# A two-layer graph network on one core: target numbers compared with a PSUM column, broadcast over the group, in place of two scalars

## The edit

Both places that make `onehotT` change in the same way. Before, one instruction `tensor_scalar` takes the 126x1024 integers of `dst_all`, subtracts the group's `base_f`, a scalar for each partition, and compares with `node_pass`, another one. Now a small `tensor_scalar` on 126x1 adds `base_f` to `node_pass` and writes the sum, the node number that each row stands for, to a column of PSUM (`node_at`, one of two columns in turn, in a bank that holds other small data of DVE). A drain follows, and then one `tensor_tensor` compares `dst_all` with that column, broadcast over the 1024 columns. The small instruction and the drain stand ahead of the waits that the large one has.

```diff
--- before.py
+++ after.py
@@ -395,6 +395,7 @@
     zeros = sb("zeros", [1, 512], BF16)
     score = sb("score", [P, HEADS0, CHUNK_TILES])
     iota_pass = k["bank"][3][:, 0:WIN]
+    node_at = [k["bank"][3][0:KWIN, 64 + u:65 + u] for u in range(2)]
     ex_ps = k["bank"][3][:, P:P + HEADS0 * CHUNK_TILES].rearrange("p (h t) -> p h t", h=HEADS0)
 
     edge_change = sb("edge_change", [P, RUN + 1])
@@ -825,10 +826,13 @@
 
             def scores_onehot(u, v, group):
 
+                dve.tensor_scalar(node_at[u], k["node_pass"][0:KWIN, :], k["base_f"][0:KWIN, bass.DynSlice(group, 1)],
+                                  None, ALU.add)
+                dve.drain()
                 dve.wait_ge(dst_in[u], 16 * (v + 1))
                 dve.wait_ge(scores_added, 2 * v + u + 1)
-                dve.tensor_scalar(onehotT[u], dst_all[u][0:KWIN, :], k["base_f"][0:KWIN, bass.DynSlice(group, 1)],
-                                  k["node_pass"][0:KWIN, :], ALU.subtract, ALU.is_equal).then_inc(onehotT_made, 1)
+                dve.tensor_tensor(out=onehotT[u], in0=dst_all[u][0:KWIN, :], in1=node_at[u].to_broadcast([KWIN, GP]),
+                                  op=ALU.is_equal).then_inc(onehotT_made, 1)
                 dve.drain().then_inc(dst_used, 1)
 
             def scores_so_far(s):
@@ -1095,6 +1099,7 @@
     message = [tiles3(part(GP)) for _ in range(2)]
     idx = k["idx1"]
     alpha = k["bank"][1][:, P:P + GROUP * HEADS1]
+    node_at = [k["bank"][1][0:KWIN, 64 + u:65 + u] for u in range(2)]
     edge_w = part(GROUPS1 * GROUP)
     assert cut[0] <= RING_COLS - NODE_ROWS
     GW = GROUP * WIN
@@ -1278,10 +1283,12 @@
             dve.wait_ge(edge_w_in, 16)
 
             def make_onehot(i, n, j):
+                dve.tensor_scalar(node_at[j % 2], k["node_pass"][0:KWIN, :], k["base_f"][0:KWIN, bass.DynSlice(i, 1)], None, ALU.add)
+                dve.drain()
                 dve.wait_ge(dst_in[j % 2], 8 * n + 16 - 8 * (j % 2))
                 dve.wait_ge(q_spread, n + 1)
-                dve.tensor_scalar(onehotT[j % 2], dst_all[j % 2][0:KWIN, :], k["base_f"][0:KWIN, bass.DynSlice(i, 1)],
-                                  k["node_pass"][0:KWIN, :], ALU.subtract, ALU.is_equal).then_inc(onehotT_made, 1)
+                dve.tensor_tensor(out=onehotT[j % 2], in0=dst_all[j % 2][0:KWIN, :], in1=node_at[j % 2].to_broadcast([KWIN, GP]),
+                                  op=ALU.is_equal).then_inc(onehotT_made, 1)
                 dve.tensor_tensor(out=onehot[j], in0=iota_pass.unsqueeze(1).to_broadcast([P, GROUP, WIN]),
                                   in1=k["drel"][:, bass.DynSlice(i * GROUP, GROUP)].unsqueeze(2)
                                   .to_broadcast([P, GROUP, WIN]), op=ALU.is_equal)
```

## The computation

```python
# layer 0
alpha = (x_i * att_src).sum(-1) + (x_j * att_dst).sum(-1) + (ef * att_edge).sum(-1)   # x_i = xl[dst], x_j = xl[src]
alpha = leaky_relu(alpha, 0.2)
e = exp(alpha - segment_max(alpha, dst)[dst])
alpha = e / (segment_sum(e, dst)[dst] + 1e-16)
out = segment_sum(x_j * alpha[..., None], dst)          # then bias, residual, layernorm, elu
# layer 1
alpha = sum(q[dst] * w * k[src], axis=-1) / sqrt(16) * cutoff
out = segment_sum(alpha[..., None] * v[src], dst)       # then residual, layernorm
```

## The kernel as it stood

| | |
|---|---|
| median of three runs | 4326.51 us (4320.23 to 4332.97) |
| the profiled execution | 4316.78 us, its span 4315.1 us |
| busy share of the span | POOL 73%, DVE 55%, PE 45%, ACT 6% |
| POOL's two groups of gathers | 1549.8 us (layer 0) and 1471.9 + 93.6 us (layer 1) |

### Its profile

One profiled execution on the slowest core, in us unless ns is written; L12 is line 12 of the kernel. 1 busy time (PEld: TensorE's weight loads), 2 busy tenths in 40 slices (PEclk: granted clock), 3 DMA queues, 4 the chain that ended last, 5 costly groups with the idle time before them and its releaser, 6 DMA issues. The chain is left out here.

```text
span 4315.1 us, 47211 instructions
## 1 busy us (share of the span) xinstructions
PE 1933.3 (45%) x10950; PEld 1609.6 (37%) x10950; DVE 2364.4 (55%) x4386; ACT 257.6 (6%) x621; POOL 3153.3 (73%) x3287
## 2 busy tenths in 40 slices
PE   3244445454344454554434444444444444444443
PEld 2133333343333333333334444434434434444443
DVE  2244455544444455444556666666656666666665
ACT  1011111010111110001100000000000000000002
POOL 5777777777777777777357777777777777777774
PEclk6667777766667776766755555555555555555555
DMA  8344454444444554544266666666676666666663
GB/s 195 94 110 125 136 136 129 133 124 131 115 113 129 136 137 126 134 122 124 51 204 205 212 203 212 207 207 203 212 230 210 209 210 203 213 210 206 206 211 106
DMA packets 363574, 709.40 MB, mean 164 GB/s; under 512 B 129032, under 2 KB 205368, under 8 KB 363272
## 3 DMA queue, kind: packets, MB, share of 16 engines
q0 software_dynamic: 130384, 326.81, 28.7%
q1 hardware_dynamic: 204456, 357.98, 25.9%
q10 hardware_dynamic: 28688, 24.16, 1.8%
HBM read 681.70 MB, written 26.97 MB: 164 GB/s over the span
## 5 line engine op out<-in xcount | busy, mean ns | idle before, releaser
L535 POOL DMA_INDIRECT ring<-x_table,idx x1612 | 1549.8, 961 | 521.0 <-issue 476.6
L1193 POOL DMA_INDIRECT ring<-kv_table,den_cols x1520 | 1471.9, 968 | 476.5 <-issue 441.6
L1235 PE MATMUL psum<-work,ring 128*128 128x42 f32 x3232 | 734.8, 420 | 420.2 <-DVE sumT L1316 227.3
L1235 PEld LDWEIGHTS psum<-work,ring 128*128 128x128 f32 x3232 | 704.5, 330 | 473.3 <-DVE sumT L1316 253.5
L1293 DVE TENSOR_TENSOR psum<-psum,ring 128x1024 f32<-128x1024 f32 x202 | 249.0, 1233 | 641.4 <-POOLq L1207 639.1
L1227 PE MATMUL psum<-ring,work 126*128 126x128 bf16 x1616 | 206.6, 308 | 730.5 <-DVE ring L1296 712.7
L636 PE MATMUL psum<-work 128*42 128x132 f32 x3232 | 448.8, 298 | 131.0 <-DVE work L930 130.8
L636 PEld LDWEIGHTS psum<-work 128*42 128x42 f32 x3232 | 382.6, 128 | 175.4 <-DVE work L930 156.3
L1227 PEld LDWEIGHTS psum<-ring,work 126*128 126x128 bf16 x1616 | 156.0, 139 | 758.4 <-issue 381.8
L857 DVE TENSOR_TENSOR score<-score,ring 128x384 f32<-128x384 f32 x17 | 13.8, 814 | 624.4 <-POOLq L541 611.1
L1296 DVE TENSOR_TENSOR ring<-psum,ring 128x1024 f32<-128x1024 f32 x202 | 247.4, 1225 | 23.9 <-issue 16.4
(11 more groups left out here) (197 smaller groups left out, 2035.3 us busy)
## 6 DMA issues: line engine op xcount, KB each, us to landing
dst_all<-dst_row_dram SPq DMA_DIRECT2D x406, 512.0 KB, 5.2
ring<-ea_dram SPq DMA_DIRECT2D x202, 512.0 KB, 4.2
ring<-x_table,idx POOLq DMA_INDIRECT x1612
ring<-kv_table,den_cols POOLq DMA_INDIRECT x1520, 3.3
ea_pair<-ea_turned_dram SPq DMA_DIRECT2D x102, 128.0 KB
kv_table<-work ACTq DMA_DIRECT2D x17, 512.0 KB, 3.1
q_table<-work ACTq DMA_DIRECT2D x17, 384.0 KB, 2.9
ring<-q_table SPq DMA_DIRECT2D x202, 31.5 KB
```

Of the source, the lines that this page charges most:

```text
L535: pool.indirect_dma_start(x_rows[:, h * CHUNK_TILES + t, :], None, k["x_table"], bass.IndirectOffsetOnAxis(idx[h][:, t:t + 1], 0))\
L1193: pool.indirect_dma_start(kv[j][:, t, :], None, k["kv_table"], bass.IndirectOffsetOnAxis(index[:, tile:tile + 1], 0))\
L1235: last = pe.matmul(sum_ps[j % 2], message[j % 2][:, t, :], onehot[j][:, t, :], start=t == 0, stop=t == GROUP - 1)
```

## Expected

POOL's own gather pace was taken to bound both layers. Removing 53.4 us of POOL's delay, less 5 us coming back, gave 48.4 us gain; from the 4326.5 us median that is 4278 us, range 4254 to 4304.

## Timing with the edit

Change in run time: -0.97%.

The changed kernel takes 4288.44 us (median of six runs, 4281.30 to 4291.45), the kernel before, run beside it, 4329.0 (4320.23 to 4333.57): a ratio of 0.9903, with an interval of 0.989 to 0.9915. The gain of 40.6 us was forecast as 48.4, and the time lies in the range given. The profiled execution took 4281.30 us, its span is 4279.6, so that 35.5 us are to be accounted for between the two traces.

The account below looks back on a forecast made before the run.

Parts of the forecast that it names:

- That the old form holds POOL and line 1307's kind of operands doesn't: Both layers: the old comparison delays POOL's gathers, one SBUF and one PSUM input doesn't; 53.4 us over 406 comparisons go.
- two scalars: Lines 830 and 1283: the form blamed for POOL's delay, two scalars and a stream from SBUF to SBUF, 0.13 us each.
- Layer 1's term, 36.8 us: Layer 1's 1616 gathers: all their time above the 0.946 us median, 36.8 us, counted as removed by the change.
- What comes back, 5 us: Layer 1: POOL, no longer held, waits more for landings; 5 us taken, between nothing and 18 us.
- half comes back: Rival: half of layer 1's delay returns as landing waits, 18 us, giving 4291 to 4297 us; chance 0.09.
- Hidden in layer 1: Layer 1: DVE's added 0.64 us a group costs nothing, as DVE waits 639.1 us for POOL, 3.3 us each time.
- the 480 worked out: Layer 1: DVE's wait before the products was to shrink from 639 to about 480 us.
- Layer 0's term, 16.6 us for line 830: Layer 0: of 28.1 us gather delay, 16.6 us is put down to line 830's comparison and counted as removed.
- 11.5 us stay: Layer 0: first 14 gathers of chunks 1 to 16, beside the softmax maxima, keep their 11.5 us of delay.
- So this is hidden too: Layer 0: DVE's added 7.7 us a chunk costs nothing, being within the tightest margin found, 17.3 us.
- The 17.3 us of margin: Layer 0: time from the second layernorm's statistics ending to the 85th gather, which needs them; the tightest margin found.
- The 329 us of the whole-length rule: Rival: each of 406 old comparisons holds POOL for its whole 0.81 us; 329 us go, time 3998; chance 0.01.

Follow-up runs that it names:

- e3: The changed kernel with the column of node numbers in SBUF instead of PSUM: 1.0151 of the kernel before, 4382.34 us.
- e5: The changed kernel with a 128x1 memset and a drain ahead of each chunk's softmax maxima: 0.9873 of the kernel before, 4264.87 us.
- e2: The change in layer 0 alone, layer 1 with the old comparison: 0.9992 of the kernel before, 4312.03 us.
- e9: e5 with the old comparison in the last chunk but one of layer 0: 0.9884 of the kernel before, 4263.46 us.
- e10: e5 with layer 1's columns made ahead and a memset and drain in place of the small instruction: 0.9886 of the kernel before, 4264.49 us.
- e4: The changed kernel with the column in SBUF, used as the one scalar of a tensor_scalar comparison: 1.009 of the kernel before, 4357.76 us.
- e7: The changed kernel with columns made ahead in both layers and the maxima started later by a memset: 0.9883 of the kernel before, 4270.59 us.

## Review

### Why the prediction was right, and what in it was wrong

- **That the old form holds POOL and line 1307's kind of operands doesn't**: shown. 0 of 202 new comparisons of layer 1 hold a gather and 1 of 204 of layer 0; moving the column alone from PSUM to SBUF brings the delay back (e3). The words "two scalars" in that step were too narrow: one scalar and two SBUF tensors hold it as well.
- **Layer 1's term, 36.8 us**: measured 37.8 by POOL's busy time (1565.5 to 1527.7) and 37.9 by the stretch.
- **What comes back, 5 us**: nothing did. The landing waits fell by 3.9 us (23.0 to 19.1); those at the fifth gather alone stayed (14.4 and 14.2). The rival "half comes back" falls with it.
- **"Hidden in layer 1"**: held; DVE's wait went from 639.1 to 449.4, near the 480 worked out.
- **Layer 0's term, 16.6 us for line 830**: the gathers outside the first 14 gained 14.0. The comparisons' own delay (16.3 us by the gathers beside them) went in full; what is missing came up at lines 841 and 844, which make `edge_change` from SBUF to SBUF: gathers held there lose 3.1 us now, 0.7 before.
- **"11.5 us stay" of the maxima's delay**: this step failed. It took the overlap of the maxima and the gathers as given, but it hangs on 0.08 us of their start. The delay became 22 (233.41 less 211.5), and e5 shows that a later start takes it away.
- **"So this is hidden too" of layer 0's DVE time**: this step failed in one place. The 17.3 us of margin were read at the 85th gather of a full chunk. The last chunk has only 76 gathers, and there `finish` of the chunk before must be past DVE some 9 us ahead of the last gather's end; it was 11.0 ahead before and is 0.5 now. Across the other runs the next scan follows some 13 us behind the end of that DVE work as soon as it is later than that. It cost 7.5 us; e2 shows it with layer 0's part alone, e9 takes it back with one chunk.
- **The 329 us of the whole-length rule**: here the length of a comparison was read as its price. The rows show holds that last to the comparison's end (last section), while comparisons that start just ahead of the next gather, 1.1 to 1.3 us behind the start of one, cost next to nothing. So 54 us in place of 329 don't speak against a hold for the whole instruction; the price hangs on where in a gather it begins.

From the 48.4 us forecast: 5 us of give-back that didn't come, 1.1 more in layer 1 and 1.6 at head and tail, less 13.1 in layer 0 and 7.5 between the layers: 35.5, which is the difference of the two profiled executions. Between the medians it is 40.6. That the time fell into the range is owed to layer 1's term, which came in full. Of layer 0's 16.6 us nothing was left, 3.5 gained and 7.5 lost behind it, and the range took that in by its width, not by anything foreseen. (By its own terms, 4320.2 less 64, the range's lower end is 4256 and not 4254, which changes nothing.)

The best version found is e5, 0.9873: the change with the maxima moved by a memset. e9 and e10 build on it and equal it within their intervals; the change as made has 0.9903.

### What to carry to other kernels

Where POOL's gathers are the pace, try the two-tensor form with one of its inputs in PSUM for a DVE instruction that runs beside them: here it held none of them up, though it is half as long again, while the scalar form did with one large input from SBUF and the two-tensor form with both inputs there. An operand that is small and used often does its work from a PSUM column. When a change lengthens a loop's body, measure the margin at the shortest pass of the loop, too, not only at the usual one. When the gain of a freed engine stays out, look at whether other instructions have come to lie on its sensitive moments: a shift of less than 0.1 us cost 10 us here, and a memset bought them back.

### What the runs showed of the hardware that was not expected

- **The hold ends with the DVE instruction, at one of two places in a gather.** A gather that starts while a holding comparison runs ends 0.82 us after the comparison's end (the median of 382 in e3, all of them 0.81 to 0.85). With the scalar form a gather can be held late as well: it then ends 0.12 us after the comparison (57 gathers before, 163 in e4, all 0.12 to 0.13), as the one of 683.39. For the first kind, the gather of 2356.88 in e3 ends 0.81 us after the comparison's end, the one of 288.66 in the changed kernel 0.82 after line 866's, and those of 2821.06 and 2841.48 before 0.82 after line 1283's. Whether a gather is met at all is decided within hundredths: the comparison of 2841.32 starts 1.09 us behind the start of the gather of 2840.23 and costs the next one 0.52 us, while the 146 that start 1.1 to 1.3 us behind a gather's start (a count over both layers before) cost 0.01 us on the average, as the one at 675.78, 1.22 us behind. So 406 comparisons of 0.81 us cost 54 us, not 329.
- **DVE can be the one held.** Old comparisons that start 0.4 to 0.5 us into a gather take 0.99 us in place of 0.81, and cost POOL less than 0.1 us on the average.
- **Work added to a waiting engine can make a kernel faster** twice over: a memset and a drain ahead of each chunk's maxima made layer 0 14.8 us shorter (e5 against the change), and a filler in each group layer 1 by 10 us (e10 against e7, one trace each).
